# Windowed attention and feed-forward block: the depthwise convolution of q as band products on TensorE over rows turned by DMA

### What is the reference?

```python
# 16 images of 256 x 40 x 40, padded and cut into windows of 14 x 14; N = 196, KEY_DIM = 16, D = 64, NH = 4
for i in range(NH):
    if i > 0:
        feat = feat + chunks[i]
    qkv = _conv1x1(feat, Wqkv[i], bqkv[i])
    q, k, v = jnp.split(qkv, [KEY_DIM, 2 * KEY_DIM], axis=1)
    q = depthwise_conv_5x5(q, Wdw[i], padding=2) + bdw[i]
    attn = softmax(einsum('bcn,bcm->bnm', q, k) * SCALE + bias[i])
    feat = einsum('bdm,bnm->bdn', v, attn)
    feats.append(feat)
src2 = _conv1x1(relu(concatenate(feats)), Wproj, bproj)
x = layernorm(src + src2)
h = _conv1x1(gelu(_conv1x1(x, Wfc1, bfc1)), Wfc2, bfc2)      # 256 -> 2048 -> 256
out = layernorm(x + h)
```

### What was edited?

q's product is made together with k's: q takes the fourth row of each channel, and the result is copied, padded, to one tile. DMA turns q so that channel and row lie across the partitions (8 channels x 14 rows = 112), twice, once for each half of the channels. Ten band products on TensorE, five column shifts for each half, then give the convolution, with its bias as a 113th row. ScalarE and VectorE split the result into a high and a low part; one DMA stores both to DRAM and three load them from there into the stacked rows. The split of k moves from VectorE to GpSimd, the copy of v from ScalarE to VectorE. The bands of head 0 are built by VectorE ahead of the first turn, those of the other heads by GpSimd. The kq product now stands one step earlier than the q product did, and the conv product one step after the scores' first unit.

```diff
-Q_AT, K_AT, V_AT = -2, (-1, 1), (0, 2)
-V_PRODUCT_AT = (0, 1)
-FIRST_STEP, LAST_STEP = Q_AT - UPT, UNITS + FEAT_LAG + 1
-ACT_TAPS_AT = (-2, -1, -1, 0, 1)
-ACT_TAPS = len(ACT_TAPS_AT)
-TAPS_BY = {-1: 9, 0: 14, 1: 18}, {-1: 7, 0: 11, 1: 15}
-POOL_TAPS = 2, 5
-Q_SPLIT_AT = 3
+KQ_AT, V_PRODUCT_AT, V_AT, CONV_AT, SPLIT_AT = (-3, -2), (-1, 1), (0, 2), 0, 1
+FRONT = KQ_AT[0]
+FIRST_STEP, LAST_STEP = FRONT - UPT, UNITS + FEAT_LAG + 1
...
-        qpad = sb("qpad", [P, PADW, PADW])
-        conv = [sb(f"conv{b}", [P, N]) for b in range(2)]
-        conv_pool, tap = sb("conv_pool", [P, N]), sb("tap", [P, N])
-        tap_act = [sb(f"tap_act{b}", [P, N]) for b in range(2)]
+        kq_f = sb("kq_f", [P, WR, PADW, GROUP])
+        q_rows = sb("q_rows", [CONV_ROWS + 1, 2, 2, GROUP * PADW])
+        conv_w = sb("conv_w", [CONV_ROWS, 2, HEADS * TAPS])
+        band_w, band_tap = (sb(n, [CONV_ROWS, 2, 5, WR]) for n in ("band_w", "band_tap"))
+        shifts, same = sb("shifts", [CONV_ROWS, PADW]), sb("same", [CONV_ROWS, CH])
         ROOM = (2 * ROWS + 5 * GROUP + 2) * N
         room = sb("room", [P, ROOM], F32R)
-        q_stack = [room[:, ROWS * N * b:ROWS * N * (b + 1)].rearrange("p (r n) -> p r n", r=ROWS) for b in range(2)]
-        q_hi, q_lo = (room[:, ROOM - N * b:ROOM - N * (b - 1)] for b in (2, 1))
-        bk_lo = sb("bk_lo", [P, HEADS])
+        q_stack = [room[:, GROUP * N * b:GROUP * N * (b + 1)].rearrange("p (n r) -> p n r", r=GROUP) for b in range(2)]
+        q_split = room[0:CONV_ROWS, ROOM - 2 * 4 * GROUP * WR:ROOM].rearrange("p (l i g n) -> p l i g n", l=2, i=2, g=2)
...
-        def tap_of(k):
-            return qpad[:, k // 5:k // 5 + WR, k % 5:k % 5 + WR]
-        def padded(a):
-            return qps[:, a:a + WR * QROW].rearrange("p (a b) -> p a b", b=QROW)[:, :, 0:WR]
-        def tap_in_psum(k):
-            return padded(QROW * (k // 5) + k % 5)
+        def taps_at(h, dy):
+            return conv_w[:, :, h * TAPS + dy * 5:h * TAPS + dy * 5 + 5].unsqueeze(3).broadcast_to([CONV_ROWS, 2, 5, WR])
+        def shift_at(dy):
+            return shifts[:, dy:dy + WR].unsqueeze(1).unsqueeze(1).broadcast_to([CONV_ROWS, 2, 5, WR])
+        def band_of(g, dx):
+            return band[dx // 4][:, g, dx % 4, :, :].rearrange("p c y -> p (c y)")
+        def band_blocks(n):
+            if n < 2:
+                to, w = band[0][0:CONV_ROWS, n, :, :, :], band_w[:, n, 0:4, :]
+            else:
+                to, w = band[1][0:CONV_ROWS, :, 0, :, :], band_w[:, :, 4, :]
+            shape = [CONV_ROWS, to.shape[1], CH, WR]
+            return to, w.unsqueeze(2).broadcast_to(shape), same[:, :].unsqueeze(1).unsqueeze(3).broadcast_to(shape)
+        def rows_dma(engine, img, g):
+            q = kq_f[:, :, :, :].rearrange("p y x r -> p y (x r)")
+            a = ROWS * (img * KD + g * CH) + ROWS - 1
+            return engine.dma_start(q_rows[0:CONV_ROWS, g, img, :], q[a:a + ROWS * (CH - 1) + 1:ROWS, :, :])
+        def band_bias(engine, h, g):
+            a = VEC["bdw"][0] + h
+            src = bass.AP(vec.tensor, vec.offset + a + ROWS * g * CH * NVEC, [[ROWS * NVEC, CH], [0, WR], [1, 1]])
+            return engine.dma_start(band_of(g, 2)[CONV_ROWS:CONV_ROWS + 1, :], src)
+        def q_load(engine, t, row):
+            return engine.dma_start(q_stack[t.t % 2][row:P:ROWS, :, :].rearrange("p n r -> p (n r)").bitcast(F32),
+                                    q_d[t.t % 2, row % 2, :, :, :].rearrange("i c n -> (i c) n"))
+        def k_load(engine, t, h):
+            rows = slice(64 * h, 64 * h + 64)
+            return engine.dma_start(k_blocks[t.t % 2][rows, h, :, :].bitcast(F32), k_all[rows, :, :].bitcast(F32))
...
+            def lay_rows(t):
+                await_(a_kq, t.chunks0 + CHUNKS)
+                if t.t == 0:
+                    await_(s_set, 5)
+                else:
+                    await_(p_cv, t.t)
+                for img in range(1 if t.t == 0 else 2):
+                    for g in range(2):
+                        rows_dma(sp, img, g).then_inc(s_rows, 16)
             def block_k(t):
                 if t.t >= 2:
                     await_(p_s, t.units0 - UPT)
                 else:
                     await_(g_set, 2)
-                await_(v_ks, t.chunks0 + CHUNKS)
+                await_(g_ks, t.chunks0 + CHUNKS)
                 for h in range(1 if t.t == 0 else 2):
-                    rows = slice(64 * h, 64 * h + 64)
-                    sp.dma_start(k_blocks[t.t % 2][rows, h, :, :].bitcast(F32), k_all[rows, :, :].bitcast(F32)).then_inc(s_kst, 16)
+                    k_load(sp, t, h).then_inc(s_kst, 16)
+            def store_conv(t):
+                await_(v_lo, t.t + 1)
+                if t.t >= 2:
+                    await_(s_qst, (t.t - 1) * 16 * PARTS)
+                dst = q_d[t.t % 2].rearrange("l i c (y n) -> c y (l i) n", y=WR)
+                dst = bass.AP(dst.tensor, dst.offset, [[GROUP * WR, CONV_ROWS], [CONV_ROWS * GROUP * WR, 8], [1, GROUP * WR]])
+                sp.dma_start(dst, q_split.rearrange("p l i g n -> p (l i g) n").bitcast(F32)).then_inc(s_cv, 16)
             def stack_q(t):
+                await_(s_cv, (t.t + 1) * 16)
                 if t.t >= 2:
                     await_(p_s, t.units0 - UPT)
                 else:
                     await_(s_set, 8)
-                for n, (row, part) in enumerate(((0, q_hi), (2, q_hi), (1, q_lo))):
-                    if t.t == 0 and n == 1:
-                        continue
-                    if n != 1:
-                        await_(v_qs, t.t * 2 + n // 2 + 1)
-                    sp.dma_start(q_stack[t.t % 2][row:P:ROWS, :, :].bitcast(F32), part[:, :].bitcast(F32)).then_inc(s_qst, 16)
+                for row in range(PARTS - (1 if t.t == 0 else 0)):
+                    q_load(sp, t, row).then_inc(s_qst, 16)
...
             for t in ALL_TURNS:
-                if t.t == TURNS - 1:
+                last = t.t == TURNS - 1
+                if last:
                     for i in range(HEADS - 1):
                         await_(s_rf[GROUPS * i], 32)
                     load_first(False)
+                lay_rows(t)
+                if last:
                     store_last(0)
+                block_k(t)
+                store_conv(t)
+                if last:
                     await_(s_rl[0], 32)
                     load_first(True)
-                    store_last(1)
-                block_k(t)
-                stack_q(t)
-                if 2 <= t.t < TURNS - 1:
-                    store_relu(ALL_TURNS[t.t - 2])
                 if not t.last:
                     await_(p_v, t.chunks0 + CHUNKS)
                     load_x(t.g, t.head + 1)
                 for n in range(PER_TURN * (t.t + 1), min(PER_TURN * (t.t + 2), len(pieces))):
                     load_piece(n)
+                stack_q(t)
+                if last:
+                    store_last(1)
+                if 2 <= t.t < TURNS - 1:
+                    store_relu(ALL_TURNS[t.t - 2])
+                if t.g == GROUPS - 1 and not t.last:
+                    await_(p_cv, t.t + 1)
+                    for g in range(2):
+                        band_bias(sp, t.head + 1, g).then_inc(s_bdw, 16)
...
-            def q_product(t, *pairs):
+            def kq_product(t, n):
+                w = CHUNK_PAIRS[n]
+                if t.t == 0 and n == 0:
+                    pe.wait_ge(v_wkq, 1)
+                if t.head == 1 and t.g == 0 and n == 0:
+                    pe.wait_ge(v_wkq, 2)
                 pe.wait_ge(s_xa[t.g], 16 * (t.head + 1))
                 if t.head > 0:
-                    pe.wait_ge(v_f, GROUP * (t.t - GROUPS) + pairs[-1] + 1)
-                if t.t > 0:
-                    pe.wait_ge(a_v, t.chunks0)
-                if t.head == 1 and t.g == 0:
-                    pe.wait_ge(s_heads, 48)
-                for p in pairs:
-                    mm = pe.matmul(front[:, 0:N], wq[:, t.head, ROWS - 1 - p:ROWS - 1 - p + P], x_in[t.g][:, p, :],
-                                   start=p == 0, stop=p == GROUP - 1)
-                if pairs[-1] == GROUP - 1:
-                    mm.then_inc(p_q, 1)
-            def k_product(t, n):
-                w = CHUNK_PAIRS[n]
-                if t.chunks0 + n == 0:
-                    pe.wait_ge(s_wk, 16)
+                    pe.wait_ge(v_f, GROUP * (t.t - GROUPS) + 2 * n + w)
                 if t.chunks0 + n > 0:
-                    pe.wait_ge(v_ks, t.chunks0 + n)
+                    pe.wait_ge(a_kq, t.chunks0 + n)
                 pe.matmul(kb[:, 0:w * N], wk[:, t.head, :], x_in[t.g][:, 2 * n:2 * n + w, :].rearrange("p a b -> p (a b)"),
-                          start=True, stop=True).then_inc(p_k, 1)
+                          start=True, stop=True).then_inc(p_kq, 1)
             def v_product(t, n):
                 if t.chunks0 + n == 0:
                     pe.wait_ge(s_wv, 16)
-                if n == 0:
-                    pe.wait_ge(a_q, t.t + 1)
                 else:
```

(209 more changed lines are left out.)

97 lines of the change are left out of this document (29 added, 68 removed).

### Where does the old version spend its time?

How to read it: one execution, slowest core, us unless ns; L and a number is a source line. 1 busy time by engine, 2 the same in 40 slices (tenths; PEclk the granted TensorE clock), 3 DMA queues, 4 the chain that set the end, 5 groups by cost and what they waited for, 6 DMA issues and landing times.

```text
span 520.6 us, 9002 instructions; the slowest of 8 cores (516.5 to 520.6 us)
## 1 busy us (share of the span) xinstructions
PE 477.6 (92%) x2872; PEld 412.7 (79%) x2872; DVE 318.9 (61%) x857; ACT 296.8 (57%) x627; POOL 290.6 (56%) x358
## 2 busy tenths in 40 slices
PE   4588979988888889999999999999999999999992
PEld 3387868878777779998888888888888888888991
DVE  8899989998999663265364437444743464242433
ACT  4578888997899674543544353435434444534441
POOL 6887887886666114553545364536453644464450
PEclk9789999998999999999999999999999999999997
DMA  8745455453323413011011101110300020001010
GB/s 189 179 112 120 93 134 129 124 131 88 86 65 99 110 36 79 1 41 41 0 32 41 41 0 44 37 41 1 65 15 23 2 62 1 0 1 40 2 41 23
DMA packets 33612, 30.85 MB, mean 59 GB/s; under 512 B 5563, under 2 KB 28219, under 8 KB 33565
## 3 DMA queue, kind: packets, MB, share of 16 engines
q1 hardware_dynamic: 33341, 30.02, 23.3%
q10 hardware_dynamic: 224, 0.25, 0.2%
HBM read 16.15 MB, written 6.89 MB: 44 GB/s over the span
## 4 chain that ended last, share of the span: by engine, by line
PE 71%; DVE 15%; DMA 5%; issue 4%; ACT 2%; SPq 2%; POOL 0%; DVEq 0%; POOLq 0%; ACTq 0%
PE bank L763 27%; PE bank L776 26%; DMA room<-room 5%; DVE conv L1031 5%; DVE nscore L1073 3%; PE bank L669 3%; PE bank L702 3%; PE bank L639 2%; PE bank L734 2%; PE bank L600 2%; PE bank L652 1%; SPq L511 1%; DVE room L1058 1%; PE bank L626 1%; PE bank L739 1%
## 5 line engine op out<-in xcount | busy, mean ns | idle before, releaser
L1324 POOL TENSOR_TENSOR room<-x_in,h_hi 128x504 fp32r<-128x504 f32 (+2 forms) x112 | 140.2, 1252 | 156.6 <-ACT x_in L956 83.4
L953 ACT ACTIVATE h_hi<-bank,vecs 128x504 fp32r<-128x504 f32 (+2 forms) x112 | 72.0, 643 | 170.8 <-PE bank L763 170.8
L776 PE MATMUL bank<-h_hi,w2h 128*128 128x504 f32 (+2 forms) x224 | 82.9, 370 | 0.1
L776 PE MATMUL bank<-room,w2h 128*128 128x504 f32 (+2 forms) x224 | 82.9, 370 | 0.0
L776 PE MATMUL bank<-h_hi,w2l 128*128 128x504 f32 (+2 forms) x224 | 82.8, 370 | 0.0
L956 ACT ACTIVATE x_in<-bank,vecs 128x504 f32<-128x504 f32 (+2 forms) x112 | 71.1, 635 | 0.0
L669 PE MATMUL bank<-vt,probt 98*98 98x98 f32 x576 | 63.1, 254 | 0.0
L902 ACT ACTIVATE prob<-nscore,nmax 98x196 f32<-98x196 f32 x144 | 58.0, 452 | 7.2 <-DVE nmax L1073 6.0
L763 PE MATMUL bank<-room,w1h 128*128 128x504 f32 x192 | 59.9, 393 | 0.0
L669 PEld LDWEIGHTS bank<-vt,probt 98*98 98x98 f32 x576 | 57.0, 170 | 0.5 <-ACT probt L910 0.2
L639 PE MATMUL bank<-room 128*98 128x392 f32 x72 | 31.9, 444 | 25.3 <-DVE nmax L1073 16.9
(11 more groups left out here) (133 smaller groups left out, 898.8 us busy)
## 6 DMA issues: line engine op xcount, KB each, us to landing
x_in<-in_xa SPq DMA_DIRECT2D x12, 294.0 KB, 4.5
room<-room SPq DMA_DIRECT2D x35, 98.0 KB, 2.0
room<-room SPq DMA_DIRECT2D x23, 147.0 KB, 2.5
relu_d<-relu SPq DMA_DIRECT2D x18, 147.0 KB, 3.5
proj_in<-relu_d SPq DMA_DIRECT2D x9, 168.0 KB, 3.0
y<-in_xr SPq DMA_DIRECT2D x9, 168.0 KB, 3.4
out<-r SPq DMA_DIRECT2D x9, 168.0 KB, 2.4
y<-in_xr SPq DMA_DIRECT2D x6, 196.0 KB, 3.2
```

Of the source, the lines that this page charges most:

```text
L776: mm = pe.matmul(acc[c][:, 0:T], w[:, f, c * P:(c + 1) * P], x[:, (p * FB + f) % HRING, 0:T], start=f == 0 and n == 0, stop=f == FB - 1 an ...
L953: act.activation(h_hi[:, b % HRING, 0:T], hid[f % 2][:, 0:T], ACT.Gelu, bias=col("b1", f)).then_inc(a_g, 1)
L1324: pool.tensor_tensor(h_lo[:, b % HRING, 0:T], h_f[b % 3][:, 0:T], h_hi[:, b % HRING, 0:T].bitcast(F32), ALU.subtract).then_inc(g_hl, 1)
```

### How fast was the old version?

| | us |
|---|---|
| time before, median of 3 runs | 521.88 |
| span of the profiled execution, slowest core | 520.6 (all cores 516.5 to 520.6) |
| TensorE busy | 477.6 (92%) |
| VectorE busy | 318.9 (61%) |
| ScalarE busy | 296.8 (57%) |
| GpSimd busy | 290.6 (56%) |
| taps on VectorE, line 1031, 147 operations | 52.3, 413 ns each |
| sums on GpSimd, line 1273, 60 operations | 36.1, 601 ns each |

### What did the forecast say?

Each attention turn was taken to be bound by a 13.5 us chain, just over TensorE's 13.1 us floor. From 521.9 us, 9 saved over 11 turns and 5.5 added at the start gave about 518, range 508 to 530.

### Faster or slower?

The edit cost 16.2% of the run time.

The kernel after takes 605.62 us (median of 4 runs, 602.78 to 609.26) against 521.31 us before (4 runs): a ratio of 1.162, 95% interval 1.155 to 1.168. It is 84 us slower. The profiled execution's span is 602.3 us, against 520.6.

The account below looks back on a forecast made before the run.

Parts of the forecast that it names:

- The bottleneck before: In the attention stage before the change, VectorE is the busiest engine, 24.01 of 25 us against 22.80 for TensorE.
- the relief of VectorE: In each turn, about 15 tap operations, some 6 us, leave VectorE and two v copies, about 1 us together, are added.
- TensorE's floor: TensorE's work in an attention turn: 12.5 us before and 13.1 after, losing three q products and gaining ten band products.
- The term of the chain that was mis-sized: In each turn's chain, the store of the split q to DRAM, put at about 3.5 us.
- The chain from the first scores to the end of both splits: In each turn, first scores, one step, the band product and both splits: 5.1 us.
- The sum for a turn: The new chain of a turn takes 13.5 us, just over TensorE's floor; a turn gains some 0.8 us.
- the last term: In each turn's chain, three issues and landings of the loads, about 4.9 us.
- The start: Before the first scores, three transfers in a row instead of one cost 5 to 6 us.
- The way to the other side: Store and loads take 5 us and not 3.5, a turn takes 15 us, and the time ends at 535 us.
- The stage behind: The feed-forward stage, from about 190 us on, is bound by TensorE and keeps its time.

### Why was the prediction wrong?

The forecast was 518 us with a range of 508 to 530; the kernel takes 605.6. The main cause is the store of the convolved q to DRAM in 896 runs of 168 bytes. It takes 6.2 us, every turn waits for it, and behind the idle time that it leaves TensorE's clock is halved. With the same 147 KB stored in 112 runs of 1344 bytes, all waits kept, the store took 2.1 us and the kernel 553.95 us: 51.7 of the 84 us came back.

- **The bottleneck before, and the relief of VectorE: right.** VectorE was the busiest engine of the attention stage, and the change took 62 us off it. It bought nothing, since the turn was then set by a chain and not by an engine's work.
- **TensorE's floor: nearly right.** 13.1 us of work in a turn was reckoned. In a kernel with 17 more matmuls in each turn that nobody reads, TensorE was busy without a gap, and a turn of 18.03 us held 5.64 us of them, so its own work is 12.4 us. The ten band products were put at 1.7 us and measured 1.96 at full clock.
- **The term of the chain that was mis-sized: the store.** It was put at 3.5 us, with no row named, and took 6.58 in the chain (6.2 in the median). A store of the same size that took 3.5 us stands on the page before, that of relu (`relu_d<-relu`, 147.0 KB, 3.5), but its runs are of 784 bytes. Of the Trainium skill, the page "DMA: Bandwidth & Descriptors", section "Why small descriptors are slow (HBM only)", names a fixed cost for each packet as a reason; the direction agrees with the 6.2 against 2.1 us of these runs. The size does not: by that section's 3 cycles for each packet beside one for each 32 bytes, an estimate, the short runs would take about 1.5 times as long, and they took 3 times as long.
- **The step that was missing: the clock.** The chain from the first scores to the end of both splits was reckoned from rows at full clock, 5.1 us. It took 8.8 (55.68 to 64.47 us); in a turn at clock 1.00, in the kernel with the store in 112 long runs, it took 5.7. TensorE had stood idle for 3 us waiting for q, its granted clock then lay at 0.50 from 57 to 67 us, and the band product took 3.73 us in place of 1.96. This feeds itself: the slow stretch delays the store, the late store brings the next idle time. Of the Trainium skill, the page "TensorE: Matmul & The Clock Gate", section "HAM oscillation — how this bites in real kernels", tells of the same pattern, a DMA wait in every round after which each round starts at the lower clock; the trace agrees. Seven matmuls in each turn that nobody reads, 2.3 us of added work, made the kernel 26.6 us faster with its slow store kept (579.05 us); part of that is the store itself, which landed in 4.8 us in the median and not in 6.2. With the store in long runs and four such matmuls the kernel took 546.4 us, and from the first scores to the last it was 172.9 us against 165.9 before and 229.5 after.
- **The sum for a turn**: 13.5 us were forecast (5.1 and 3.5 and 4.9). In the kernel after, the turn from 55.68 us on has 8.8 us to the end of the splits, 6.8 to the landing of the store and 4.2 to that of the loads, 19.8 in all; the next has 10.4, as its band product also waits for its rows until 81.06 us, then 6.7 and 4.6, 21.7 in all. Only the last term held.
- **The start: seen, but too small.** 5.5 us were forecast; the first scores came 17.2 us later (35.3 against 18.1). The chain there has a small bias load that lands at 12.9 us, rows by 18.6, a band product of 4.0 us and a store of 8.15 us. Removing the bias load gained nothing (610.22 us), as the row transfers are issued at the end of SyncE's list of first loads and took its place. The store in long runs shortened this part by 4.9 us.
- **The way to the other side** was the right one, a store slower than reckoned. It was given 5 us in place of 3.5, 15 us a turn, and 535 us, and the kernel came out 70 us above that, at 20.7 us a turn in the two turns read. The store itself was 1.6 us above its 5; the larger part missing is TensorE's links at the lower clock, 8.8 us and not 5.1, and in the second turn 10.4.
- **The stage behind** kept its time, as forecast: 336.6 us before and 337.5 after.

What is not shown: how the 12 to 13 us of late start that remain with the store in long runs are divided between the list of first loads, the row transfers and the band product; how the 84 us divide between the store and the clock, as the added matmuls changed both; and what fills the DMA queue when the store is taken off the chain, where the row transfers took up to 4.95 us instead of 2.0. No time exists for a kernel whose loads of q wait for no store at all. The kernels with the store in long runs load q in another order, so 553.95 and 546.4 us are prices of the layout and not of a kernel that computes the block.

### What carries over to other kernels?

Work taken off the busiest engine is worth nothing if the trip through memory that it costs makes the chain of each turn the longer limit: add up the chain link by link, each transfer with a price from rows of its own run length, and compare it with the floor of the engine that is left. A chain that comes out near or above that floor leaves TensorE idle, and then the links that are TensorE's own should be priced at the lower clock as well (8.8 us here against 5.7). A store that turns data is better laid so that the runs at its memory end are long (2.1 us against 6.2). What the load then costs, if it takes over the awkward order, was not measured: the loads kept their order here.

### What was not expected of the hardware?

- A store of 147 KB from 112 partitions took 6.2 us in runs of 168 bytes and 2.1 us in runs of 1344, a ratio of 3 for the same bytes. With the short runs the median differed from core to core, 4.6 to 6.3 us, and with the long ones it did not, 2.0 to 2.1.
- In the kernel after, 2 to 4 us of nearly idle TensorE were followed in turn after turn by ten microseconds at clock 0.50, although it worked nearly without a gap in the first of them (9.92 of 10 us busy, 57 to 67). In the kernel before, a stretch with 0.52 us of work in 2 (32 to 34 us) was followed by about 3.3 us at the lower level (35.4 to 38.7). But not each such stretch does it. In this one of the kernel before, TensorE worked for 0.50 us in 3, and its clock stayed at 1.00, there and up to 100 us:

```profile
75.00:78.00 3.00, 0.50 (x2) 0.16 (x1) 1.33 (x8) 1.85 (x5) 2.71 (x5) 1.00 0.71 82
```

- In the first two turns of the kernel after the profile shows a clock of 1.00, but the band product takes 4.04 us in both (at 18.66 and 39.40 us), as it does at 0.50 later, and 1.96 where the clock was held. There the durations speak against the clock that is shown.
- Work without use can pay: 2.3 us of matmuls a turn, whose result nobody reads, made the kernel 26.6 us faster.
